# A depthwise convolution moved from VectorE to diagonal matmuls, and part of a gate chain from VectorE to ScalarE

### Which function is being tuned?

```python
x = x + _layernorm(_L0_attn_ref(_layernorm(x, axis=-1), ...))

u = jnp.einsum('ntc,hc->nth', x, W_in)            # DIM 1024, HIDDEN 1536
gate, xh = jnp.split(u, 2, axis=-1)
xh = _causal_depthwise_conv(xh, conv_w, conv_b)   # y = b + sum_k w[:, k] * xp[:, k:k + T], K = 4
g = jnp.einsum('nth,gh->ntg', xh, W_gates) + b_gates
forget, inp = jnp.split(g, 2, axis=-1)
log_alpha = -8.0 * jax.nn.softplus(forget_base) * jax.nn.sigmoid(forget)
alpha = jnp.exp(log_alpha)
beta = jnp.sqrt(1.0 - alpha ** 2 + 1e-06)
xs = beta * jax.nn.sigmoid(inp) * xh
h = _rglru_scan(alpha, xs)
out = jnp.einsum('nth,dh->ntd', jax.nn.gelu(gate, approximate=False) * h, W_out)
```

### What does the change do?

The four taps of the convolution become four accumulating matmuls with diagonal 128x128 matrices, twelve chunks of them in a stage, on the two PSUM banks of the projection; ScalarE adds the bias and writes `sxh`. The diagonals are a new input, loaded once at the start with a cast to bf16. In the gate chain the scaling moves into the Exp on ScalarE, the square moves there as well, and its sign into the operation behind it.

```diff
-            c_ccol = asb("c_ccol", [128, NC_H, 4], F32)
-            convacc = asb("convacc", [128, ST], F32)
+            c_diag = asb("c_diag", [128, NC_H, 4, 128], BF16)
...
-            cw_cnt = g_dma(c_ccol[:], d_ccol, tag="diag")
+            cw_cnt = g_dma(c_diag[:], d_diag, tag="diag")
...
-                xhw_t = guard.get("sxh_t")
+                xhw = [g for k2 in ("sxh_t", "sxh_v") if (g := guard.get(k2))]
                 for c in range(NC_H):
-                    v_op(lambda v, c=c: v.tensor_scalar(
-                            out=convacc[:], in0=xhpre[:, c, 3:3 + ST],
-                            scalar1=c_ccol[:, c, 0:1], scalar2=c_cb[:, c:c + 1],
-                            op0=OP.mult, op1=OP.add),
-                         waits=(dw if c == 0 else []), tag=f"conv{st}")
-                    for dtap in range(1, 4):
-                        v_op(lambda v, c=c, dtap=dtap: v.scalar_tensor_tensor(
-                                out=convacc[:],
-                                in0=xhpre[:, c, 3 - dtap:3 - dtap + ST],
-                                scalar=c_ccol[:, c, dtap:dtap + 1],
-                                in1=convacc[:], op0=OP.mult, op1=OP.add),
+                    b = c % 2
+                    for dtap in range(4):
+                        t_mm(pb[b][:, :], c_diag[:, c, dtap, :],
+                             xhpre[:, c, 3 - dtap:3 - dtap + ST],
+                             start=(dtap == 0), stop=(dtap == 3),
+                             waits=(bank_wait(b) + (dw if c == 0 else [])),
                              tag=f"conv{st}")
-                    v_op(lambda v, c=c: v.tensor_copy(
-                            out=sxh[:, c, :], in_=convacc[:]),
-                         waits=([xhw_t] if (c == 0 and xhw_t) else []),
+                    tcnt = S.n["t"]
+                    a_op(lambda a, c=c, b=b: a.activation(
+                            out=sxh[:, c, :], in_=pb[b][:, :], func=AF.Identity,
+                            bias=c_cb[:, c:c + 1], scale=1.0),
+                         waits=[("t", tcnt)] + (xhw if c == 0 else []),
                          tag=f"evconv{st}")
-                    xh_a[c] = ("v", S.n["v"])
-                guard.pop("xhpre_roll", None)
+                    bank_guard[b] = ("a", S.n["a"])
+                    xh_a[c] = ("a", S.n["a"])
+                guard["xhpre_roll"] = ("t", S.n["t"])
...
-                    v_op(lambda v, pp=pp, mi=mi: v.tensor_scalar(
-                            out=ssf[:, pp, :], in0=ssf[:, pp, :],
-                            scalar1=c_cvec[:, mi:mi + 1], scalar2=None, op0=OP.mult),
-                         waits=[sig_done], tag=f"la{st}")
-                    vc = S.n["v"]
+                    a_op(lambda a, pp=pp, mi=mi: a.activation(
+                            out=ssf[:, pp, :], in_=ssf[:, pp, :], func=AF.Exp,
+                            scale=c_cvec[:, mi:mi + 1]),
+                         waits=[cvec_v], tag=f"alpha{st}")
                     a_op(lambda a, pp=pp: a.activation(
-                            out=ssf[:, pp, :], in_=ssf[:, pp, :], func=AF.Exp),
-                         waits=[("v", vc)], tag=f"alpha{st}")
-                    al_done = ("a", S.n["a"])
-                    v_op(lambda v, pp=pp: v.scalar_tensor_tensor(
-                            out=sa2[:, pp, :], in0=ssf[:, pp, :], scalar=-1.0,
-                            in1=ssf[:, pp, :], op0=OP.mult, op1=OP.mult),
-                         waits=[al_done], tag=f"na2{st}")
-                    return S.n["v"]
+                            out=sa2[:, pp, :], in_=ssf[:, pp, :],
+                            func=AF.Square),
+                         tag=f"na2{st}")
+                    return S.n["a"]
...
                                     func=AF.Identity,
-                                    bias=np.float32(1.0), scale=1.0),
-                                 waits=[("v", yv[mj])], tag=f"y1{st}")
+                                    bias=np.float32(1.0), scale=-1.0),
+                                 tag=f"y1{st}")
```

More of the change, by code:

```diff
@@ L84, in build_nc @@
     d_wi_g = dt("wi_gate", [NC_H, 128, NC_D, 128], F32, kind="ExternalInput").ap()
-    d_ccol = dt("convcol", [128, NC_H, 4], F32, kind="ExternalInput").ap()
+    d_diag = dt("convdiag", [128, NC_H, 4, 128], F32, kind="ExternalInput").ap()
     d_wg = dt("wgates", [NC_G, 128, NC_H, 128], F32, kind="ExternalInput").ap()
@@ L345, in build_nc @@
                  waits=[("a", S.n["a"])], tag="cvec")
+            cvec_v = ("v", S.n["v"])
             v_op(lambda v: v.memset(xhpre[:, :, 0:3], 0.0), tag="haloz")
@@ L509, in midchain @@
                     pp = mi % 2
-                    sig_done = ("a", sig_cnt[mi])
-                    v_op(lambda v, pp=pp, mi=mi: v.tensor_scalar(
-                            out=ssf[:, pp, :], in0=ssf[:, pp, :],
-                            scalar1=c_cvec[:, mi:mi + 1], scalar2=None, op0=OP.mult),
-                         waits=[sig_done], tag=f"la{st}")
-                    vc = S.n["v"]
-                    a_op(lambda a, pp=pp: a.activation(
-                            out=ssf[:, pp, :], in_=ssf[:, pp, :], func=AF.Exp),
-                         waits=[("v", vc)], tag=f"alpha{st}")
-                    al_done = ("a", S.n["a"])
-                    v_op(lambda v, pp=pp: v.scalar_tensor_tensor(
-                            out=sa2[:, pp, :], in0=ssf[:, pp, :], scalar=-1.0,
-                            in1=ssf[:, pp, :], op0=OP.mult, op1=OP.mult),
-                         waits=[al_done], tag=f"na2{st}")
-                    return S.n["v"]
+                    a_op(lambda a, pp=pp, mi=mi: a.activation(
+                            out=ssf[:, pp, :], in_=ssf[:, pp, :], func=AF.Exp,
+                            scale=c_cvec[:, mi:mi + 1]),
+                         waits=[cvec_v], tag=f"alpha{st}")
+                    a_op(lambda a, pp=pp: a.activation(
+                            out=sa2[:, pp, :], in_=ssf[:, pp, :],
+                            func=AF.Square),
+                         tag=f"na2{st}")
+                    return S.n["a"]
                 def midtail(mi, main):
@@ L1100, in _prep_shared @@
     cw = i["L0_attn_conv_w"]
-    ccol = np.ascontiguousarray(
-        cw.reshape(NC_H, 128, 4)[:, :, ::-1].transpose(1, 0, 2)).astype(np.float32)
+    diag = np.zeros((128, NC_H, 4, 128), np.float32)
+    kk = np.arange(128)
+    for c in range(NC_H):
+        for d in range(4):
+            diag[kk, c, d, kk] = cw[c * 128:(c + 1) * 128, 3 - d]
     wg = np.ascontiguousarray(
@@ L1116, in _prep_shared @@
     d = {
-        "wi_gate": w_in_gate, "wi_xh": w_in_xh, "convcol": ccol,
+        "wi_gate": w_in_gate, "wi_xh": w_in_xh, "convdiag": diag,
         "wgates": wg, "wout2": wo,
```

### What does the profiler show before the change?

One profiled execution on the slowest core, in us unless ns is written; L12 is line 12 of the kernel. 1 busy time (PEld: TensorE's weight loads), 2 busy tenths in 40 slices (PEclk: granted clock), 3 DMA queues, 4 the chain that ended last, 5 costly groups with the idle time before them and its releaser, 6 DMA issues.

```text
span 5746.1 us, 52099 instructions; the slowest of 8 cores (5721.5 to 5746.1 us)
## 1 busy us (share of the span) xinstructions
PE 3963.8 (69%) x15800; PEld 1587.7 (28%) x16112; DVE 2667.9 (46%) x4288; ACT 1223.5 (21%) x1779; POOL 630.4 (11%) x1187
## 2 busy tenths in 40 slices
PE   3545445653554555488888888887588888888885
PEld 0211112221211212033333333332133333333331
DVE  4353554544343343454444455444545444445544
ACT  0412314130412314121111122111112111111211
POOL 1000000110111111001111111110010111111010
PEclk7777777877887787699999999998699999999997
DMA  3343423432524434024333333432033433333341
GB/s 47 62 61 51 67 46 62 77 58 41 81 41 65 60 59 65 15 50 68 59 66 59 67 55 68 72 61 54 22 57 60 74 61 60 65 62 60 60 74 39
DMA packets 179598, 335.11 MB, mean 58 GB/s; under 512 B 19456, under 2 KB 39968, under 8 KB 179328
## 3 DMA queue, kind: packets, MB, share of 16 engines
q0 software_dynamic: 175168, 323.38, 34.8%
q1 hardware_dynamic: 4160, 8.39, 0.4%
HBM read 646.29 MB, written 8.39 MB: 114 GB/s over the span
## 4 chain that ended last, share of the span: by engine, by line
PE 59%; DVE 16%; ACT 11%; DMA 6%; issue 6%; DVEq 1%; POOL 0%; ACTq 0%; another core or an unknown queue 0%; POOLq 0%
PE pb L165 59%; ACT bufA L911 3%; DVE convacc L463 3%; DMA wi<-wi_xh 3%; DMA wi<-wi_gate 2%; DVE sa L535 1%; DVE sa L520 1%; ACT L516 1%; ACT ssf L516 1%; ACT sa L587 1%; ACT L569 1%; DMA wo<-wout 1%; DVE convacc L457 1%; DVE ssi L529 1%; DVE ssi L532 1%
## 5 line engine op out<-in xcount | busy, mean ns | idle before, releaser
L165 PE MATMUL pb<-xn,wq 128*128 128x512 bf16 x9030 | 2028.5, 380 | 275.6 <-ACT bufA L911 265.4
L165 PEld LDWEIGHTS pb<-xn,wq 128*128 128x128 bf16 x9216 | 881.2, 98 | 1428.6 <-issue 409.5
L165 PE MATMUL pb<-sxh,wg 128*128 128x512 bf16 x2256 | 614.1, 431 | 541.7 <-ACT ssf L569 361.7
L165 PE MATMUL pb<-a_s,w2s 128*128 128x512 bf16 x2258 | 547.4, 403 | 127.8 <-DVE a_s L966 124.5
L911 ACT ACTIVATE bufA<-pb,c_b1g 128x512 f32<-128x512 f32 x256 | 175.9, 687 | 1679.3 <-PE pb L165 1679.3
L165 PE MATMUL pb<-sxnbf,wi 128*128 128x512 bf16 x1128 | 316.6, 424 | 300.9 <-DMA wi<-wi_gate 128.8
L916 DVE SCALAR_TENSOR_TENSOR bufA<-pb,c_b3g,bufA 128x512 f32<-128x512 f32 x256 | 192.2, 751 | 672.3 <-ACT bufA L911 672.3
L165 PEld LDWEIGHTS pb<-sxh,wg 128*128 128x128 bf16 x2304 | 240.9, 107 | 915.7 <-issue 725.9
L165 PEld LDWEIGHTS pb<-a_s,w2s 128*128 128x128 bf16 x2304 | 232.0, 102 | 435.2 <-issue 200.8
L945 DVE TENSOR_TENSOR bufA<-bufA,bufC 128x512 f32<-128x512 f32 x288 | 199.5, 693 | 241.0 <-ACT bufC L940 241.0
L1000 DVE TENSOR_TENSOR racc<-racc,pb 128x512 f32<-128x512 f32 x224 | 154.0, 688 | 287.2 <-PE pb L165 287.2
(11 more groups left out here) (148 smaller groups left out, 3096.3 us busy)
## 6 DMA issues: line engine op xcount, KB each, us to landing
wg<-wgates POOLq DMA_DIRECT2D x192, 384.0 KB, 5.2
wq<-w1g POOLq DMA_DIRECT2D x128, 256.0 KB, 3.8
wq<-w3g POOLq DMA_DIRECT2D x128, 256.0 KB, 4.6
wq<-w1l POOLq DMA_DIRECT2D x128, 256.0 KB, 6.1
wq<-w3l POOLq DMA_DIRECT2D x128, 256.0 KB, 6.9
w2s<-w POOLq DMA_DIRECT2D x128, 256.0 KB, 5.2
wi<-wi_xh POOLq DMA_DIRECT2D x96, 256.0 KB, 4.1
wi<-wi_gate POOLq DMA_DIRECT2D x48, 256.0 KB, 4.0
```

What stands on the lines that cost most here:

```text
L165: t.matmul(o, l, r, start=s1, stop=s2),
```

### What were the times without the change?

| what | us |
|---|---|
| time, median of 2 (both) | 5794.57 (5756.62, 5832.53) |
| time of the profiled execution | 5747.68 |
| its span | 5746.1 |
| PE busy | 3963.8 (69%) |
| DVE busy | 2667.9 (46%) |
| ACT busy | 1223.5 (21%) |
| DVE convolution, L463 (x288), L457 (x96), L469 (x96) | 216.4, 52.5, 41.0 |
| DVE L511 and L520 in the gate chain (x96 each) | 46.7, 66.5 |
| ACT in the gate chain, each of L516, L581, L587, L592 (x96, 630 ns) | 60.4 |
| ACT table loads at L516 and L569 (x48 each, 1283 ns) | 61.6 each |

### What did the forecast say?

The prediction took VectorE's convolution as the attention part's bottleneck, with TensorE or later VectorE work waiting behind it. Terms: 112 + 57 - 10 - 21 = 138 us off 5,748 us, giving 5,610 us, range 5,540 to 5,690.

### Did it help?

Faster: a run takes 3.4% less time than it did.

The kernel became faster. Ratio of its time to that of the kernel before: 0.966, 95% interval 0.9593 to 0.9727. The profiled execution took 5,585.46 us, with a span of 5,583.9 us on its slowest core, against 5,747.68 and 5,746.1 us before: 162.2 us less of span. The two profiled times alone give a ratio of 0.972, inside that interval. (In many executions the cores of one die run at a lower granted clock and take longer, which puts the medians over all runs at 5,786.18 us after and 5,818.66 us before; the ratios leave these out, and where an experiment has only such executions, the cores of the other die are read.)

What follows compares the result with a forecast made beforehand.

Steps and rivals of the forecast that it cites:

- A prefix stage gains 28 us: Stages 0 to 3: 48 matmuls on TensorE, about 18 us, replace a 46 us wait; 28 us gained per stage, 112 total.
- Stages 5 to 7 gain 19 us each: Layernorm statistics no longer queue behind VectorE's convolution: 18 + 10 + 4 us instead of 51, three times 19, 57 us.
- Stage 4 loses 10 us: In stage 4 the gate projections already cover the convolution, so moving it to TensorE loses about 10 us.
- The diagonals delay the start by 21 us: At kernel start, 3.1 MB of diagonals are read ahead of the first input, losing 21 us.
- The gate chain stays level: Table load's end to first product: nine ScalarE operations of 0.63 us with small gaps take the same 6.5 us.
- The strongest way to a slower kernel: Gate chain: Square and Exp share no table, four more loads per pair, 246 us, about 5,855 us; slower by over 2%: 0.05.
- The rival that keeping TensorE awake did it: Stages 0 to 3, posed with the experiments: TensorE not falling idle gives at least 20 us per stage; no chance given.
- the lower load on VectorE as such: All eight convolutions, posed with the experiments: gain spread evenly, so undoing stages 4 to 7 gives about 5,665 us; no chance given.

### Why was the prediction right in direction and size, and where its terms were off?

The main cause: twelve chunks of convolution, 60 instructions in a row on VectorE, stood where TensorE had nothing else to do (stages 0 to 3) or where the next statistics had to queue behind them (stages 5 to 7). As 48 matmuls with diagonal matrices they took 11.9 us on TensorE, and in stages 0 to 3 that stood in place of a 46 us wait. With the convolution on TensorE and the gate chain left as before, the ratio was 0.9689 (interval 0.9666 to 0.9712), all of the gain; with the gate chain alone changed it was 1.0008 (0.9979 to 1.0036). The forecast was 5,610 us, 138 us off the profiled time; the profiled time fell by 162 us, to 5,585.46. The parts of the sum, one by one; where eight cores are named, their traces were averaged, since single cores differ by up to 20 us over stages 0 to 3:

- *A prefix stage gains 28 us, four times 112.* Right in mechanism, too small: the four gained 137 us on the slowest core and 129 on the mean of eight. The mis-sized term is the matmuls' cost. It was put at 17 us per stage by a stretch of gate matmuls that began after a wait, 6.39 us for 18. The 48 took 11.91 us, 0.25 us each, because they follow the projection without a pause; the granted clock over them was 1.00, the 2.4 GHz level, while over the old wait it was 0.53. The forecast also took TensorE to rest through the 46 us; it was busy 6.34 us of them with gate matmuls, which in the new kernel still have to follow. With the convolution on TensorE in stages 0 to 3 only, those stages again took 821.5 us.
- *Stages 5 to 7 gain 19 us each, 57 in all.* Right: on the mean of eight cores the three stages gained 18, 20 and 19 us. Between the two slowest cores the gain was 46, as the one that was slowest after took 1,014.6 us for these stages where the mean was 1,004.9; before, both were near 1,061. With the gate chain put back the mean gain was 63, so the chain took some 6 us of it. The stretch up to the broadcast of the layernorm's statistics became 20 us shorter in stage 5 (51.9 to 31.8), but that its length came out as forecast was in part luck, as two terms erred against each other: the matmuls took 11.9 us instead of 18, and the row sums 14.5 instead of 10, since there are two sets of 16, over the output and over its squares (7.03 and 7.55 us). The arithmetic behind them took 5.4 us instead of 4.
- *Stage 4 loses 10 us, since the gate projection had covered the convolution.* Too large, where the covering was right: it lost 6.8 us on the slowest core and 2.1 on the mean of eight, whose single values run from 245.7 to 257.9 us. With VectorE's convolution put back in stages 4 to 7 it took 251.1 us, what it had taken before.
- *The diagonals delay the start by 21 us.* Too large: 9.4. The term took the two loads as one after the other at the first one's rate. The first input landed 23.9 us after its issue instead of 14.5, though 1,536 KB of diagonals had been issued just ahead of it and landed after 13.9 us, so the two overlapped. The piece of the chain after, and the line of the diagonals' load with its size and its time to landing:

```profile
12.27 23.91 DMA sxbf<-xin
```

```profile
c_diag<-convdiag POOLq DMA_DIRECT2D x1, 1536.0 KB, 13.9
```

- *The gate chain stays level: nine ScalarE operations of 0.63 us for the 6.5 us before.* This step failed, by little: with the convolution on TensorE the moved chain cost 12 to 16 us. The timeline of one pair after, from the table load to the first product:

```profile
338.98 1.28 ACT L508 ACT_TABLE_LOAD   x1
340.27 0.72 ACT L508 ACTIVATE ssf<-ssf,c_cvec 128x512 f32<-128x512 f32 x1
341.09 0.63 ACT L512 ACTIVATE sa<-ssf 128x512 f32<-128x512 f32 x1
...
341.81 0.72 ACT L508 ACTIVATE ssf<-ssf,c_cvec 128x512 f32<-128x512 f32 x1
342.62 0.63 ACT L512 ACTIVATE sa<-ssf 128x512 f32<-128x512 f32 x1
343.35 1.35 ACT L573 ACTIVATE sa<-sa 128x512 f32<-128x512 f32 x2
...
346.97 0.69 DVE L521 TENSOR_TENSOR ssi<-sa,ssi 128x512 f32<-128x512 f32 x1 [19.05 <-ACT sa L584]
```

  The first product comes 7.99 us after the table load begins (338.98 to 346.97); in the kernel before it came after 7.82 (462.47 to 470.29). The Exp that reads its scale from a column took 723 ns instead of 629, two of them in a pair. The 0.17 us are 8 us over 48 pairs, an estimate from this one pair. With the chain put back on VectorE beside a convolution on TensorE, the median time was 5,564.7 us instead of 5,580.7, and the mean span of all cores 5,548.8 instead of 5,560.5. With the chain moved beside a convolution on VectorE, no cost was seen (ratio 1.0008). Where the part beyond 8 us comes from, and why nothing of it shows in the second case, stays open. The Trainium skill, "ScalarE: Activation LUTs", section "What ACT_TABLE_LOAD costs", says that each operand given as a column of 128 values adds about 93 ns to an ACTIVATE; the trace agrees, with 723 against 629.
- *The strongest way to a slower kernel: Square and Exp need tables of their own, 246 us.* It did not come. The table loads are 48 at the Exp and 48 at the Sigmoid, before and after. The Trainium skill, "ScalarE: Activation LUTs", section "Table sets: the hidden batching unit", says that cheap functions such as copy and identity lie in every set; that Square behaves so beside Exp is shown here by the counts.

The rival that keeping TensorE awake did it was tried by itself. With 160 extra matmuls per prefix stage beneath VectorE's convolution, the granted clock in the wait rose from 0.53 to 1.00, and the span was 5,741.0 us against 5,746.1: hardly anything. In stages 0 to 3 it gained 6 us on the mean of eight cores, against 129 for the change. Nor is the gain the lower load on VectorE as such. VectorE lost 423 us of busy time, and the span 162; with the convolution back on VectorE in stages 4 to 7 alone, the slowest of the four cores that were read took 5,632.4 us, 48.5 more than with all on TensorE: half of the convolutions, but not half of the gain.

### What carries over to other kernels?

A block of work is worth moving by what waits behind it, stage by stage: the same convolution was worth 34 us in one stage, 15 to 20 in another and nothing where a projection covered it. Here matmuls behind a wait took 0.35 us each and matmuls without a pause 0.25: price matmuls that are to follow others without a pause at the rate of matmuls that do so, not of those behind a wait. Taking the neighbouring chain off VectorE at the same time brought nothing. That this is because each of its steps is waited for on either engine, so that only their sum counts, fits the two timelines (7.82 us before, 7.99 after) but was not tested by itself.

### What did the runs show of the hardware beside that?

- TensorE at full granted clock instead of 0.53 during 46 us of waiting gained 1.9 us behind the wait. Here the low clock was a sign of the wait and little of its cost.
- Two large loads issued half a microsecond apart on one queue overlapped: 1,536 KB landed after 13.9 us and the 1,024 KB behind it after 23.9 us, where the 1,024 KB had taken 14.5 with no large load ahead of it.
- A column operand for the scale made an Exp of 128x512 slower by 94 ns (723 against 629).
